# Cross-attention with a routed feed-forward: the output path by way of transposes in the auxiliary bank

## The chip, the cores and the metric

One core of one Trainium2 chip. The metric is the time of one execution of the program in microseconds (us); lower is better.

## What is computed

32 batches (B) of 100 queries (N) by 128 features (D). Each batch attends to 1444 context vectors with 16 heads of 8 features, then every row goes through one of 8 experts, chosen by its largest product with a centroid.

```python
xn = layernorm(x)                                   # (32, 100, 128)
q, k, v = xn @ wq.T, ctx @ wk.T, ctx @ wv.T         # split in 16 heads of 8
attn = softmax(q @ k.T * 8 ** -0.5)                 # per head, over 1444
x = x + (attn @ v) @ wo.T + bo
z = layernorm(x)
e = argmax(z @ centroids.T)
t = layernorm(z) * ln_g[e] + ln_b[e]
x = x + z + relu(t @ W1[e] + b1[e]) @ W2[e] + b2[e]
```

## The kernel before, in words

The program has two phases. In the first the 32 batches run one after another; each ends with its rows, normalized, written by an indirect transfer into the region of their expert. In the second, 32 tiles of 128 rows pass through the experts. The change touches the first phase alone.

In a batch the attention is 16 units of work. For each unit TensorE writes scores (`scores`, L1055) of 128 context positions by heads and queries into one of two sets of three PSUM banks, ScalarE takes exponentials (L501), and TensorE weighs the values with them (`weigh`, L1074). `weigh` adds up in one bank, `O_BANK`. Its stationary operand has 17 columns per head pair: two heads' eight features each, and a column of ones, whose result is the sum of the exponentials. Since stationary operands of pairs of heads are shared, each pair leaves 17 rows by 200 columns: the 200 are the queries of the first and of the second head, and each side has only its own half of the rows of use. Four pairs lie at partitions 0, 32, 64 and 96, and two such groups (`h`) side by side.

TensorE's order is written by hand. `batch` runs over pairs of units: scores two units ahead, then `weigh` of the pair; at the half steps between, `beside(slot)` issues small jobs by the table `SLOT`. Slots 2k and 2k + 0.5 stand between scores and weigh of a pair, 2k + 1 and 2k + 1.5 behind the weigh. The jobs are: V0 to V2 (values of the next batch), K0 to K2 (keys of the batch after that, L993), T (transpose of the normalized queries, L999), Q (their product with the query weight, L1004), O (product with the output weight, L1021), R0 (transpose of the new rows, L1028), R1 (product with the centroids, L1033), R2 (ranks within the experts, L1039 and L1040). All of them write one bank, `AUX_BANK`. Semaphore `aux_ps` counts jobs issued and done, `aux_free` counts jobs that VectorE has read out. Each job waits for the one ahead of it:

```python
pe.wait_ge(aux_free, n)
nc.tensor.matmul(ps[:, AUX_BANK, 0:N], wq_s[:, :], xnT[:, :], start=True, stop=True).then_inc(aux_ps, 1)
```

VectorE has its own order, also by hand (`batch` under `block.vector`). It reads each job out: `take_values` (L630, L637), `split_keys` (three bf16 terms, L616, L621, L624, the third term on POOL, L301), `query_stats`, `query_norm` (xn, L579), `add_bias` (L586), `residual` (x + product, L675), `take_xT` (xnT, L590), `row_variance`, `row_norm` (y_s, L688), `split_queries` (L601 to L605, where L602 writes qrest), `take_yT`, `choose`, `y_norm`, `place_rows`. A `Chain` makes the next instruction wait for the one before. Square roots (x_rstd, r_rstd, y_rstd) are POOL's.

The output of a batch is handled during the next one: `copy_out` (L645) copies the output bank to o_raw. `spread_sums` (L650) shuffles the row of sums over each 32 partitions, `pick` (L658, L659, twice) chooses each row's side, for sums and for values, by a mask, `invert` (L663) takes reciprocals of 128 by 200, `divide` (L669) multiplies. The result has features in partitions, with gaps; `output` multiplies it with a weight laid out with the same gaps, wox, in two accumulating products. POOL adds up sums and reciprocals over all batches (`check_sums`, L308, L309), and `judge_sums` at the end decides whether everything has to be done again in a safer way, which it does not for these inputs.

SP loads contexts and spreads the key and query terms (L427, L431) for the batch two ahead.

Of the kernel before, what the change touches and what calls it, by code (L numbers as in the profile page):

```python
# [22 lines left out]
ALU = mybir.AluOpType  # L23
# [5 lines left out]
H, HD = 16, 8  # L29
P = 128  # L30
# [26 lines left out]
def by_side(wT):  # L57
# [14 lines left out]
JOBS = ["V0", "V1", "V2", "K0", "K1", "K2", "O", "T", "Q", "R0", "R1", "R2"]  # L72
PREPARE = ["K0", "K1", "K2", "T", "Q"]

SLOT = {"V0": 0, "V1": 1, "V2": 2, "K0": 3, "K1": 5, "K2": 7, "O": 8.5, "T": 10, "Q": 11,
# [11 lines left out]
    "late": ["V0", "V1", "V2", "O", "R0", "R1", "R2"],  # L87
    "last": [n for n in JOBS if n[0] in "OR"],
    "after": ["O", "B0", "R0", "R1", "R2"],
# [33 lines left out]
def build(nc, x, ctxT, wqT, wkT, wvT, woT, wox, sides, bo, centT, pack, w2, b2, ident, rank, headmask, lower, ids, first_row,  # L123
          prefix, tile_row, pad_row, out):
    with ExitStack() as stack:
# [10 lines left out]
        wox_s = sb("wox_s", [P, 2, D])  # L136
        sides_s = sb("sides_s", [P, 2])
# [29 lines left out]
        ok_col = sb("ok_col", [P, 1])  # L167
        bok = sb("bok", [1, 1])
        s_inv, s_all, s_inv_all = (sb(n, [P, 2 * N]) for n in ("s_inv", "s_all", "s_inv_all"))
# [10 lines left out]
        class Carver:  # L180
# [4 lines left out]
            def __call__(self, shape, dt=F32):  # L185
# [10 lines left out]
                if len(names) > 1:  # L196
# [13 lines left out]
        o_raw, o_sum = (cut([P, 4 * N]) for _ in range(2))  # L210
        o_tmp, o_pick, s_pick, o_norm = (cut([P, 2 * N]) for _ in range(4))
# [19 lines left out]
                  ("pad", pad_s[:, :], pad_row), ("wox", wox_s[:, :, :], wox), ("sides", sides_s[:, :], sides),  # L231
# [3 lines left out]
                  ("tile_row", tile_row_s[:, :], tile_row), ("wo", wo_s[:, :], woT),  # L235
# [13 lines left out]
        o_copied, o_steps, o_ready = sems("o_copied o_steps o_ready")  # L249
# [16 lines left out]
        X_STEPS, R_STEPS, Q_STEPS, O_STEPS = 2, 8, 2, 6  # L266
# [15 lines left out]
        def _(pool):  # L282
# [41 lines left out]
            def store_rows(b, data, par, before):  # L324
# [8 lines left out]
                nc.gpsimd.tensor_tensor(y_rstd[:, :], y_var[:, :], half_s[0:N, :], ALU.pow).then_inc(y_std, 1)  # L333
                nc.gpsimd.tensor_copy(rows[par][:, 2 * D:2 * D + 1].bitcast(I32), ids_s[:, bass.ds(data, 1)])\
# [13 lines left out]
            def finish_rows(b, par, before):  # L348
                check_sums(b)
                row_norm(b)  # L350
                store_rows(b, b, par, before)
# [10 lines left out]
            with pool.Fori(0, B // 2 - 2) as i:  # L362
                prepare(i * 2 + 3, 1)
                finish_rows(i * 2, 0, i)
                prepare(i * 2 + 4, 0)
                finish_rows(i * 2 + 1, 1, i)
            prepare(B - 1, 1)
            for b in range(B - 4, B):
# [7 lines left out]
            with pool.If(unbounded):  # L376
                with pool.Fori(0, B // 2) as i:
                    for par in range(2):
                        query_norm(i * 2 + (B + par))
                        row_norm(i * 2 + (B + par))  # L380
                        store_rows(i * 2 + (B + par), i * 2 + par, par, i + B // 2)
# [168 lines left out]
        def _(dve):  # L550
# [9 lines left out]
            for k, (s, n) in enumerate([(pv_done, PSLOTS), (sc_ps, 2 * UNITS), (o_ready, 1), (g_v_ps, 1), (f_y_ps, 2),  # L560
# [80 lines left out]
            def copy_out(b):  # L641
                dve.wait_ge(pv_done, (b + 1) * UNITS + PSLOTS)

                dve.wait_ge(o_ready, b + 1)
                nc.vector.tensor_copy(o_raw, ps[:, O_BANK, 0:4 * N]).then_inc(o_copied, 1)  # L645

            def spread_sums(b):
# [4 lines left out]
                return link  # L652

            def pick(link, dst, src):

                both = src.rearrange("p (h s n) -> p h s n", h=2, s=2)
                tmp, d = (a.rearrange("p (h n) -> p h n", h=2) for a in (o_tmp, dst))
                link(nc.vector.tensor_scalar(tmp, both[:, :, 0, :], sides_s[:, 0:1], None, ALU.mult))  # L658
# [661 lines left out]
```

## Time and profile before

| | us |
|---|---|
| median of 3 runs | 1014.83 |
| lowest, highest | 1013.54, 1015.26 |
| the profiled execution, its own time | 1013.84 |
| its span in the profile | 1011.9 |
| TensorE busy (matmuls) | 915.8 |
| VectorE busy | 600.8 |
| ScalarE busy | 609.8 |
| POOL busy | 316.8 |

A busy time is the sum over one engine's instructions. An fp32 product shows as two records, a transpose as one; records of TensorE overlap their neighbours, so that a job's place in the stream is read from start to start. A figure in square brackets behind a row of a timeline is how long the engine sat idle ahead of it, and behind the arrow stands what ended that.

### The profile page before, as it was taken

Reading aid. Unit: us, or ns where it says so; the run is one execution under the profiler, and the core shown is the slowest. Engines: PE = TensorE matmul, PEld = TensorE weight load, DVE = VectorE, ACT = ScalarE, POOL = GpSimd, SP = SyncE. Lnnn points to the kernel's source line nnn. Section 1 sums busy time; section 2 is a strip of 40 time slices with the busy share of each in tenths; the row PEclk is TensorE's granted clock in tenths of the full one; section 3 lists DMA queues with packets and bytes.
Section 4 is the critical chain, followed back from the end, with each engine's and each line's share of the span. In section 5 each row is a group of like instructions: output and inputs, shape, how many; then the busy total and the mean of one; then the engine's idle time right before and its main releaser. Section 6 shows DMA issues by size and latency. Waiting matters only on the chain.

```text
span 1011.9 us, 31053 instructions
## 1 busy us (share of the span) xinstructions
PE 915.8 (90%) x11169; PEld 652.6 (64%) x11170; DVE 600.8 (59%) x1668; ACT 609.8 (60%) x642; POOL 316.8 (31%) x526
## 2 busy tenths in 40 slices
PE   4799999999999999999999999999999999935993
PEld 2466666666666666666666666666666667625883
DVE  5366666666666666666666666666666665342321
ACT  0456667666666666666666676666666667802551
POOL 3113333323333323232333333233322232131664
PEclk8799999999999999999999999999999999956997
DMA  6588544444455555554554444444555544504761
GB/s 176 131 186 237 125 114 112 114 112 114 110 122 127 127 127 127 127 119 110 123 126 119 114 112 114 113 113 110 126 127 127 127 99 99 131 6 136 205 199 36
DMA packets 81104, 126.00 MB, mean 125 GB/s; under 512 B 35170, under 2 KB 46637, under 8 KB 80940
## 3 DMA queue, kind: packets, MB, share of 16 engines
q1 hardware_dynamic: 76204, 117.27, 47.8%
q0 software_dynamic: 3136, 5.08, 1.8%
q10 hardware_dynamic: 1728, 3.18, 1.1%
q8 instruction: 22, 0.36, 0.2%
q14 instruction: 14, 0.11, 0.0%
HBM read 41.37 MB, written 8.68 MB: 49 GB/s over the span
## 4 chain that ended last, share of the span: by engine, by line
PE 66%; DVE 14%; POOL 7%; issue 6%; SPq 4%; DMA 2%; DVEq 0%; ACT 0%; POOLq 0%; ACTq 0%
PE ps L1074 24%; PE ps L1055 17%; PE ps L993 9%; PE ps L1012 9%; POOL out_x L389 3%; DVE arena L621 2%; DVE arena L616 2%; PE ps L1021 2%; POOL r_rstd L322 2%; POOL arena L386 1%; SPq L431 1%; SPq L427 1%; DVE y_s L688 1%; PE ps L1039 1%; PE ps L1028 1%
## 5 line engine op out<-in xcount | busy, mean ns | idle before, releaser
L501 ACT ACTIVATE arena<-ps 128x1200 f32<-128x1200 f32 x512 | 571.8, 1169 | 310.6 <-PE ps L1055 309.5
L1055 PEld LDWEIGHTS ps<-arena 96*128 96x128 bf16 x3072 | 264.6, 99 | 84.6 <-issue 69.0
L1055 PE MATMUL ps<-arena 96*128 96x200 bf16 x3072 | 309.3, 250 | 10.8 <-DMA arena<-arena 9.8
L1074 PE MATMUL ps<-arena 128*17 128x200 f32 x6144 | 315.4, 338 | 0.0
L301 POOL TENSOR_TENSOR arena<-arena 128x482 bf16<-128x482 f32 (+1 forms) x96 | 108.2, 1127 | 404.4 <-DVE arena L624 404.4
L1074 PEld LDWEIGHTS ps<-arena 128*17 128x17 f32 x6144 | 154.8, 97 | 92.4 <-issue 22.0
L1012 PE MATMUL ps<-wv_s,arena 128*128 128x128 f32 (+1 forms) x768 | 112.1, 287 | 0.0
L993 PE MATMUL ps<-arena,wk_s 128*128 128x482 f32 (+1 forms) x192 | 105.6, 635 | 6.7 <-DMA arena<-in_ctxT 6.1
L630 DVE COPY arena<-ps 128x512 f32<-128x512 f32 (+1 forms) x96 | 62.3, 649 | 79.9 <-PE ps L1012 76.4
L616 DVE CAST arena<-ps 128x482 bf16<-128x482 f32 (+1 forms) x96 | 63.2, 658 | 76.4 <-PE ps L993 69.7
L1012 PEld LDWEIGHTS ps<-wv_s,arena 128*128 128x128 f32 (+1 forms) x768 | 92.8, 189 | 14.9 <-DVE arena L630 10.4
L531 ACT ACTIVATE arena<-ps,arena 128x128 f32<-128x128 f32 x128 | 36.7, 367 | 71.9 <-PE ps L1227 70.8
L339 POOL DMA_INDIRECT y_dram<-row,slot_i x32 | 34.0, 1061 | 110.8 <-DVE slot_i L724 107.3
L621 DVE TENSOR_TENSOR arena<-ps,arena 128x482 f32<-128x482 f32 (+1 forms) x96 | 63.3, 659 | 8.7
L993 PEld LDWEIGHTS ps<-arena,wk_s 128*128 128x128 f32 x192 | 29.8, 194 | 38.9 <-issue 18.0
L663 DVE RECIPROCAL s_inv<-arena 128x200 f32<-128x200 f32 x32 | 44.3, 1385 | 0.1
L624 DVE CAST arena<-arena 128x482 bf16<-128x482 f32 (+1 forms) x96 | 39.6, 412 | 3.3
L389 POOL DMA_INDIRECT out_x<-arena x32 | 31.8, 992 | 28.2 <-POOL arena L386 26.1
L1227 PE MATMUL ps<-arena 128*128 128x128 f32 x256 | 36.5, 288 | 3.1 <-DVE arena L952 3.1
L1241 PE MATMUL ps<-w_s,arena 128*128 x256 | 36.0, 285 | 2.6 <-ACT arena L531 1.4
L1021 PE MATMUL ps<-wox_s,arena 128*100 128x128 f32 x128 | 22.1, 296 | 16.8 <-DVE arena L621 11.9
L1227 PEld LDWEIGHTS ps<-arena 128*128 128x128 f32 x256 | 32.9, 201 | 4.7 <-DVE arena L952 4.4
(107 smaller groups left out, 684.1 us busy)
## 6 DMA issues: line engine op xcount, KB each, us to landing
arena<-arena SPq DMA_DIRECT2D x192, 361.0 KB, 6.9
arena<-in_ctxT SPq DMA_DIRECT2D x32, 722.0 KB, 4.1
arena<-arena SPq DMA_DIRECT2D x384, 12.5 KB
arena<-in_pack SPq DMA_DIRECT2D x20, 259.0 KB, 2.9
arena<-y_dram SPq DMA_DIRECT2D x32, 128.5 KB, 2.2
arena<-in_pack ACTq DMA_DIRECT2D x12, 259.0 KB
y_dram<-pad_s SPq DMA_DIRECT2D x8, 385.5 KB, 5.1
w_s<-in_w SPq DMA_DIRECT2D x1, 2048.0 KB, 8.6
```

What stands on the lines that cost most here:

```text
L301: nc.gpsimd.tensor_tensor(kparts[par][:, 2, m0:m0 + mn], krest[j][:, 0:mn], kparts[par][:, 1, m0:m0 + mn], ALU.subtract).then_inc(k_split, 1)
L389: nc.gpsimd.indirect_dma_start(out.rearrange("b n d -> (b n) d"), bass.IndirectOffsetOnAxis(ap=y_t[j][:, 2 * D:2 * D + 1].bitcast(I32), ax ...
L501: nc.scalar.activation(probs[u % PSLOTS], ps[:, r:r + UB, 0:4 * N], ACT.Exp, scale=SCALE)\
L616: nc.vector.tensor_copy(parts[:, 0, m0:m0 + mn], kp).then_inc(k_steps, 1)
L621: nc.vector.tensor_tensor(krest[j][:, 0:mn], kp, parts[:, 0, m0:m0 + mn], ALU.subtract)\
L630: ins = nc.vector.tensor_copy(va[par][:, t0:t0 + whole, :, 0:VW - 1], ps[:, bank, 0:whole * D].rearrange("m (t p d) -> m t p d", t=whole, ...
L663: link(nc.vector.reciprocal(s_inv[:, :], s_pick))
L993: nc.tensor.matmul(ps[:, bank, 0:mn], wk_s[:, :], ctx_s[par][:, m0:m0 + mn], start=True, stop=True)\
L1012: last = nc.tensor.matmul(ps[0:mn, bank, k * D:(k + 1) * D], ctx_s[par][:, t * P:t * P + mn], wv_s[:, :], start=True, stop=True)
L1055: last = nc.tensor.matmul(ps[:, UB * (u % 2) + k, i * 2 * N:(i + 1) * 2 * N], ks[par][:, p, t * P:(t + 1) * P], qs[par][:, p, :], start=Tr ...
L1074: last = nc.tensor.matmul(ps[q:q + VW, O_BANK, c:c + 2 * N], va[par][:, t, p, :], probs[u % PSLOTS][:, k, i * 2 * N:(i + 1) * 2 * N], star ...
L1227: ins = nc.tensor.matmul(ps[:, HIDDEN[j % 2] + c // 2, (c % 2) * P:(c % 2 + 1) * P], w[:, c * P:(c + 1) * P], f_x[j % 2], start=True, stop ...
```

## The change

Only the output path of a batch is made anew. The raw output, features in partitions, is transposed in four pieces into the auxiliary bank (job OT), so that queries are in partitions and each head's sum is one element of a row. VectorE takes the 16 sums of a row, their reciprocals (100 by 16), and multiplies each head's eight values by its own, in two instructions (one per side). The result, 100 by 128, is transposed back (job OX), copied, and multiplied with the plain output weight in one product (job O). The shuffle, the picks, the wide reciprocal, the division, the weight wox and the masks go. `check_sums` and `judge_sums` work on 100 by 16. The table of slots, VectorE's order and POOL's order are written anew. The batch has 14 jobs in the auxiliary bank in place of 12.

```diff
-JOBS = ["V0", "V1", "V2", "K0", "K1", "K2", "O", "T", "Q", "R0", "R1", "R2"]
+JOBS = ["V0", "V1", "OT", "V2", "OX", "K0", "O", "K1", "K2", "T", "Q", "R0", "R1", "R2"]
...
-SLOT = {"V0": 0, "V1": 1, "V2": 2, "K0": 3, "K1": 5, "K2": 7, "O": 8.5, "T": 10, "Q": 11,
+SLOT = {"V0": 0, "V1": 1, "OT": 2, "V2": 3.5, "OX": 4.5, "K0": 5, "O": 7, "K1": 7.5, "K2": 9.5, "T": 11, "Q": 12,
         "R0": 12.5, "R1": 13.5, "R2": 14.5}
...
+            def batch(b, other, before):
+                last_part(b + 2, 1 - other, 0)
+                check_sums(b - 1)
+                last_part(b + 2, 1 - other, 1)
+                query_norm(b + 2)
+                row_norm(b - 1)
+                last_part(b + 2, 1 - other, 2)
+                add_rows(b - 1, other, before)
+                store_rows(b - 1, b - 1, other)
...
-                link(nc.vector.stream_shuffle(o_sum, o_raw, [2 * HD] * 32))
-                link(nc.vector.tensor_scalar(tmp, both[:, :, 0, :], sides_s[:, 0:1], None, ALU.mult))
-                link(nc.vector.scalar_tensor_tensor(out=d, in0=both[:, :, 1, :], scalar=sides_s[:, 1:2], in1=tmp,
-                                                    op0=ALU.mult, op1=ALU.add))
-                link(nc.vector.reciprocal(s_inv[:, :], s_pick))
-                nc.vector.tensor_tensor(o_norm, o_pick, s_inv[:, :], ALU.mult).then_inc(o_ready, 1)
+            def normalize(b, n):
+                link = Chain(dve, o_steps, b, O_STEPS)
+                both = ps[0:N, AUX_BANK, :].rearrange("n (c s t r) -> n c s t r", c=2, s=2, t=4)
+                heads = o_norm.rearrange("n (c t s d) -> n c t s d", c=2, t=4, s=2)
+                sums, inverse = (a[:, :].rearrange("n (c s t) -> n c s t", c=2, s=2) for a in (s_sum, s_inv))
                 dve.wait_ge(s_checked, b * 2 + 2)
+                dve.wait_ge(aux_ps, n + 1)
+                link(nc.vector.tensor_copy(sums, both[:, :, :, :, 2 * HD]))
+                link(nc.vector.reciprocal(s_inv[:, :], s_sum[:, :]))
+                for s in range(2):
+                    ins = nc.vector.tensor_tensor(heads[:, :, :, s, :], both[:, :, s, :, s * HD:(s + 1) * HD],
+                                                  inverse[:, :, s, :].unsqueeze(3).to_broadcast([N, 2, 4, HD]), ALU.mult)
+                    if s == 0:
+                        link(ins)
+                    else:
+                        ins.then_inc(aux_free, 1)
+            def take_oT(n):
+                dve.wait_ge(aux_ps, n + 1)
+                nc.vector.tensor_copy(oT, ps[:, AUX_BANK, 0:N]).then_inc(aux_free, 1)
...
                 if previous:
-                    rlink = residual(b - 1, b - 1, job(b, "O", kind))
+                    row_norm(b - 1, rlink)
                 if keys:
                     take_xT(job(b, "T", kind))
                 if previous:
-                    row_variance()
-                    row_norm(b - 1, rlink)
+                    y_variance()
                 if keys:
                     split_queries(b + 2, par, job(b, "Q", kind), half + 1)
...
-                pe.wait_ge(o_ready, b + 2)
-                for c in range(2):
-                    last = nc.tensor.matmul(ps[0:N, AUX_BANK, 0:D], o_norm[:, c * N:(c + 1) * N], wox_s[:, c, :],
-                                            start=(c == 0), stop=(c == 1))
+                nc.tensor.matmul(ps[0:N, AUX_BANK, 0:D], oT, wo_s[:, :], start=True, stop=True).then_inc(aux_ps, 1)
+            def turn_out(b, n):
+                pe.wait_ge(aux_free, n)
+                pe.wait_ge(o_copied, b + 2)
+                for g in range(4):
+                    last = nc.tensor.transpose(ps[0:N, AUX_BANK, g * P:(g + 1) * P], o_raw[:, g * N:(g + 1) * N], ident_s[:, :])
                 last.then_inc(aux_ps, 1)
+            def turn_back(n):
+                pe.wait_ge(aux_free, n)
+                nc.tensor.transpose(ps[:, AUX_BANK, 0:N], o_norm, ident_s[0:N, 0:N]).then_inc(aux_ps, 1)
```

How the order of instructions moves, at three places. The rows name line, operation, output and inputs; REGISTER_ALU and ISA are register and wait instructions.

First place: TensorE, around the output product O. Before, it stands between scores and weigh (a row is half a scores pair):

```order
L1050 REGISTER_ALU
L1055 MATMUL ps<-arena 128x200 x6
L1018 REGISTER_ALU
L1021 MATMUL ps<-wox_s,arena 100x128 x2
L1074 MATMUL ps<-arena 17x200 x12
```

Now it stands behind a weigh, and the next key chunk K1 follows at once:

```order
L1080 MATMUL ps<-arena 17x200 x12
L1015 REGISTER_ALU
L1016 MATMUL ps<-wo_s,arena 100x128
L989 REGISTER_ALU
L990 MATMUL ps<-arena,wk_s 128x482
```

Between O and the next job in the auxiliary bank lay a weigh and a scores group; now there is nothing.

Second place: TensorE, around T (the transpose of xn), Q (the product with wq_s) and R0 (the transpose of y_s). Before:

```order
L998 REGISTER_ALU
L999 MATMUL ps<-ident_s,xn 128x100
L1074 MATMUL ps<-arena 17x200 x12
L1003 REGISTER_ALU
L1004 MATMUL ps<-xnT,wq_s 128x100
L1050 REGISTER_ALU
L1055 MATMUL ps<-arena 128x200 x6
L1050 REGISTER_ALU
L1055 MATMUL ps<-arena 128x200 x6
L1026 REGISTER_ALU
L1028 MATMUL ps<-ident_s,y_s 128x100
```

Now:

```order
L995 REGISTER_ALU
L996 MATMUL ps<-ident_s,xn 128x100
L1056 REGISTER_ALU
L1061 MATMUL ps<-arena 128x200 x6
L1056 REGISTER_ALU
L1061 MATMUL ps<-arena 128x200 x6
L1000 REGISTER_ALU
L1001 MATMUL ps<-xnT,wq_s 128x100
L1032 REGISTER_ALU
L1034 MATMUL ps<-ident_s,y_s 128x100
```

A weigh group stood between T and Q and a scores group between Q and R0; now a scores group stands between T and Q, and Q and R0 are neighbours.

Third place: VectorE, around the addition of bo (the row x_s<-x_s,bo_s) and the copy of T to xnT. Before:

```order
L579 TENSOR_SCALAR xn<-x_s,x_mv,x_rstd 100x128
L586 TENSOR_TENSOR x_s<-x_s,bo_s 100x128
L279 REGISTER_ALU
L674 REGISTER_ALU
L675 ISA
L675 TENSOR_TENSOR x_s<-x_s,ps 100x128
L678 BN_STATS r_stats<-x_s 100x6
L279 ISA
L589 REGISTER_ALU
L590 COPY xnT<-ps 128x100
L683 BN_AGGR r_mv<-r_stats 100x2
L688 TENSOR_SCALAR y_s<-x_s,r_mv,r_rstd 100x128
```

Now:

```order
L590 TENSOR_SCALAR xn<-x_s,x_mv,x_rstd 100x128
L597 TENSOR_TENSOR x_s<-x_s,bo_s 100x128
L276 REGISTER_ALU
L695 TENSOR_SCALAR y_s<-x_s,r_mv,r_rstd 100x128
L698 BN_STATS y_stats<-y_s 100x6
L276 REGISTER_ALU
L600 REGISTER_ALU
L601 COPY xnT<-ps 128x100
L702 BN_AGGR y_mv<-y_stats 100x2
L608 REGISTER_ALU
```

Ahead of the copy to xnT stood the residual addition and its statistics; now the normalization of the rows (y_s) and the statistics of that stand there.

## Rows read from the trace of the kernel before

**Rows 1.** the page: busy time by engine (part 1), granted clock by fortieths (part 2)
```profile
PE 915.8 (90%) x11169; PEld 652.6 (64%) x11170; DVE 600.8 (59%) x1668; ACT 609.8 (60%) x642; POOL 316.8 (31%) x526
PEclk8799999999999999999999999999999999956997
```

**Rows 2.** instructions of line 1021, from 80 to 840 us: durations, first and last start
```profile
L1021 PE MATMUL ps<-wox_s,arena x116: 272/273/353, 82.5 to 836.3; 128*100 128x128 f32 x116
```

**Rows 3.** timeline of TensorE, one batch: start, us, engine line operation [idle before <-releaser]
```profile
451.15 1.20 PE L1055 MATMUL ps<-arena 96*128 96x200 bf16 x12
452.28 1.22 PE L1074 MATMUL ps<-arena 128*17 128x200 f32 x24
...
456.62 1.07 PE L993 MATMUL ps<-arena,wk_s 128*128 128x480 f32 x2
457.53 1.19 PE L1055 MATMUL ps<-arena 96*128 96x200 bf16 x12
459.14 0.68 PE L1021 MATMUL ps<-wox_s,arena 128*100 128x128 f32 x4 [0.41 <-DVE arena L621]
459.75 1.23 PE L1074 MATMUL ps<-arena 128*17 128x200 f32 x24
460.90 1.20 PE L1055 MATMUL ps<-arena 96*128 96x200 bf16 x12
461.94 0.25 PE L999 MATMUL ps<-ident_s,xn 100*128 100x100 f32 x1
462.12 1.22 PE L1074 MATMUL ps<-arena 128*17 128x200 f32 x24
463.27 0.47 PE L1004 MATMUL ps<-xnT,wq_s 128*128 128x100 f32 x2
463.57 1.20 PE L1055 MATMUL ps<-arena 96*128 96x200 bf16 x12
465.03 0.30 PE L1028 MATMUL ps<-ident_s,y_s 100*128 100x100 f32 x1 [0.26 <-DVE qrest L602]
465.27 1.23 PE L1074 MATMUL ps<-arena 128*17 128x200 f32 x24
```

**Rows 4.** timeline of VectorE, the same stretch of that batch
```profile
459.44 0.34 DVE L579 TENSOR_SCALAR xn<-x_s,x_mv,x_rstd 100x128 f32 x1
459.81 1.08 DVE L586 TENSOR_TENSOR x_s<-x_s,bo_s 100x128 f32 x1
461.13 0.29 DVE L675 TENSOR_TENSOR x_s<-x_s,ps 100x128 f32<-100x128 f32 x1 [0.23 <-DVE x_s L586]
...
462.23 0.26 DVE L590 COPY xnT<-ps 128x100 f32<-128x100 f32 x1 [0.49 <-PE ps L999]
...
463.52 0.34 DVE L688 TENSOR_SCALAR y_s<-x_s,r_mv,r_rstd 100x128 f32<-100x128 f32 x1 [0.93 <-POOL r_rstd L322]
...
464.72 0.26 DVE L602 TENSOR_TENSOR qrest<-ps,arena 128x100 f32<-128x100 f32 x1
```

**Rows 5.** timeline of TensorE, the batch before the last
```profile
859.77 0.60 PE L1021 MATMUL ps<-wox_s,arena 128*100 128x128 f32 x4
860.30 1.22 PE L1074 MATMUL ps<-arena 128*17 128x200 f32 x24
```

**Rows 6.** VectorE's groups by line and form: busy us, mean ns | idle before
```profile
L663 DVE RECIPROCAL s_inv<-arena 128x200 f32<-128x200 f32 x32 | 44.3, 1385 | 0.1
L721 DVE TENSOR_TENSOR place<-ps,run 100x8 f32<-100x8 f32 x32 | 5.3, 165 | 14.2 <-PE ps L1040 14.2
```

**Rows 7.** timeline of the end: last batch, and behind it
```profile
886.25 0.54 POOL L308 TENSOR_TENSOR s_all<-s_all,arena 128x200 f32<-128x200 f32 x1 [14.99 <-DMA y_dram<-pad_s]
...
895.97 0.57 DVE L645 COPY arena<-ps 128x400 f32<-128x400 f32 x1 [1.40 <-issue]
...
900.82 1.15 PE L1021 MATMUL ps<-wox_s,arena 128*100 128x128 f32 x4 [4.97 <-DVE arena L669]
```

More of the change, by code:

```diff
@@ L86 @@
     "middle": JOBS,
-    "late": ["V0", "V1", "V2", "O", "R0", "R1", "R2"],
+    "late": [n for n in JOBS if n[0] in "VOR"],
     "last": [n for n in JOBS if n[0] in "OR"],
-    "after": ["O", "B0", "R0", "R1", "R2"],
+    "after": ["OT", "OX", "O", "B0", "R0", "R1", "R2"],
     "again": ["T", "Q", "O", "R0", "R1", "R2"],
@@ L362, in _ @@
             with pool.Fori(0, B // 2 - 2) as i:
[L363 to L368, printed above, removed]
+                batch(i * 2 + 1, 0, i)
+                batch(i * 2 + 2, 1, i)
+            batch(B - 3, 0, B // 2 - 2)
+            for b in range(B - 3, B):
                 if b == B - 2:
@@ L766, in batch @@
                 if previous:
-                    invert(olink)
+                    take_oT(job(b, "OX", kind))
                 if keys:
                     split_keys(b + 2, par, 0, job(b, "K0", kind), half + 1)
+                    xlink = query_stats(b + 2, b + 2)
                 if previous:
-                    divide(None if values else job(b, "O", kind))
+                    rlink = residual(b - 1, b - 1, job(b, "O", kind))
                 if keys:
-                    xlink = query_stats(b + 2, b + 2)
                     split_keys(b + 2, par, 1, job(b, "K1", kind), half + 1)
                     query_variance()
+                if previous:
+                    row_variance()
+                if keys:
                     split_keys(b + 2, par, 2, job(b, "K2", kind), half + 1)
@@ L812, in _ @@
             prepare(1, "first", "a")
-            for name in ("x1", "rank", "run", "sides"):
+            for name in ("x1", "rank", "run"):
                 dve.wait_ge(loaded[name], 16)
@@ L824, in _ @@
             copy_out(B - 1)
-            dve.wait_ge(o_copied, B + 1)
-            olink = spread_sums(B - 1)
-            pick(olink, s_pick, o_sum)
-            invert(olink)
-            pick(olink, o_pick, o_raw)
-            divide(job(B, "O", "after"))
+            normalize(B - 1, job(B, "OT", "after"))
+            take_oT(job(B, "OX", "after"))
             rlink = residual(B - 1, B - 1, job(B, "O", "after"))
@@ L1151, in _ @@
             batch(B - 1, B // 2 - 1, 1, "last")
-            output(B - 1, job(B, "O", "after"))
+            turn_out(B - 1, job(B, "OT", "after"))
+            turn_back(job(B, "OX", "after"))
+            output(job(B, "O", "after"))
             pe.wait_ge(aux_free, job(B, "B0", "after"))
             pe.wait_ge(b_col, 1)
-            nc.tensor.transpose(ps[0:1, AUX_BANK, 0:P], ok_col[:, :], ident_s[:, :]).then_inc(aux_ps, 1)
+            nc.tensor.transpose(ps[0:1, AUX_BANK, 0:N], ok_col[:, :], ident_s[0:N, 0:N]).then_inc(aux_ps, 1)
             rowsT(B - 1, job(B, "R0", "after"))
@@ L1277 @@
     woT = lay(np.asarray(L0_xattn_wo).T)
-    wox = np.zeros((4, 32, 2, D), np.float32)
-    wox[:, 0:2 * HD] = woT.reshape(2, 4, 2 * HD, D).transpose(1, 2, 0, 3)
-    second = (np.arange(P) % 32 // HD == 1).astype(np.float32)
     pack = np.zeros((E, P, PACK), np.float32)
@@ L1295 @@
         "wqT": by_side(lay(np.asarray(L0_xattn_wq).T)), "wkT": by_side(lay(np.asarray(L0_xattn_wk).T)),
-        "wvT": lay(np.asarray(L0_xattn_wv).T), "woT": woT, "wox": wox.reshape(P, 2, D),
-        "sides": np.stack([1 - second, second], 1),
+        "wvT": lay(np.asarray(L0_xattn_wv).T), "woT": woT,
         "bo": lay(np.broadcast_to(np.asarray(L0_xattn_bo), (N, D))),
```

65 lines of the change are left out of this document (26 added, 39 removed).

## The prediction, written before the changed kernel ran

> **What bounds the kernel now.** The page's first part comes first: TensorE is busy 90% of the span, VectorE and ScalarE about 60% each, and the granted clock reads full speed over all of the middle [rows 1]. ScalarE's 609.8 us are 19.1 us for each of 32 batches. The product with the output weight starts first at 82.5 us, and its last record in the middle batches starts at 836.3 [rows 2], 0.4 behind the first of its four; 116 records are 29 batches of four, so a middle batch lasts (835.9 - 82.5) / 28 = 26.91 us. ScalarE fits in that with room, so TensorE's instruction stream sets the period: its work, plus the waits in it.
>
> Then the order of time on TensorE within one batch [rows 3]. I use distances from start to start, since the busy times overlap. Pairs of score groups (L1055) and weigh groups (L1074) alternate. Scores to weigh with nothing between is 1.13 us (451.15 to 452.28), weigh to scores 1.15 (459.75 to 460.90), so a bare pair is 2.28. Between them stand the small jobs, all of which write the one auxiliary bank: a job may start only when VectorE has read the last one out. There are three waits in a batch: 0.41 us ahead of the output product (for the last key chunk's subtraction), 0.26 ahead of the transpose R0 (for qrest), and a third for the one-hot rows ahead of R2, whose place and partners the change leaves alone. A hand-over costs what the pair of rows shows: T ends 462.19 and VectorE starts at 462.23 [rows 3, 4], 0.04 us; qrest ends 464.98 and R0 starts at 465.03, 0.05 us. If a full half pair stands between two jobs, this disappears in it. If two jobs stand in one gap, TensorE pays all of it, since its queue is in order.
>
> **The change part by part.** The order listings show where the jobs go: OT between scores and weigh of the second pair, V2 after that weigh, OX in the next pair, O and K1 together in one gap, K2 one pair later than before, T after the weigh that follows, and Q and R0 together in one gap.
>
> *The old output block goes.* In the stretch from K2's start to the weigh after R0, before is 456.62 to 465.27, 8.65 us [rows 3]. It holds two pairs and a scores group, the wait, O's four records, T, Q and R0.
>
> *The same stretch after.* K2's start is my zero. TensorE alone: scores at 0.91, weigh at 2.04, T at 3.19. T needs xn, which today starts 2.82 after K2 and ends at 3.16 (459.78) [rows 4]; with 0.05 for the hand-over T starts at 3.21, so no real wait. But take_xT now stands on VectorE behind add_bias and row_norm. The 1.08 us addition runs until 4.27 (460.89); then a gap that was 0.03 to 0.23 in like places (0.23 ahead of the 461.13 row), I take 0.1; y_s 0.34 and its statistics 0.29 (the 0.29 of L675), another such gap of 0.15, and the copy of xnT 0.26: it ends near 5.42, Q starts at 5.47. TensorE would be ready for Q at 3.21 + 0.18 + 0.06 + 1.04 = 4.49, so **a new wait of about 1.0 us**. Q's two records take 0.47, the hand-over 0.04, the cast and the subtraction 0.26 each with 0.03 between, and 0.05 back [rows 3, 4]: R0 starts 1.11 after Q, where a free stream would take 0.30, **0.8 us of wait**. The weigh follows 0.24 later, at 6.82. With the pair of 2.28 that now lies ahead of K2, 9.10 against 8.65: +0.45.
>
> *O and K1 in one gap.* The operands of O are long ready, so O starts at once. Its two records end about 0.51 later (Q's 0.47, and 28 more columns), VectorE starts at 0.55, the residual addition takes 0.29 [rows 4], K1 starts at 0.89. K0's split ends about half a microsecond before it, so VectorE is free. +0.89, of which 0.6 is wait.
>
> *OT.* Four records of 128x100 against 128x128, the form of L1021. Without a wait ahead these take 0.53 (859.77 to 860.30) [rows 5]. A transpose as T takes 0.25 alone, and puts 1.04 + 0.18 - 1.13 = 0.09 between the groups around it [rows 3]. So four are between 0.36 and, one after another, 1.00; I take 0.53, since the form is the same. On VectorE the sum copy is like L721's 0.17; the reciprocal today takes 1.385 us for 200 columns [rows 6], and by L721's fixed part (about 0.15) 6.2 ns a column, so 0.25 for 16; the two multiplications of 64 columns lie between L721's 0.17 and the 0.26 of 100 columns, 0.22. With gaps of 0.03 that is 0.95, and with 0.07 and 0.05 around it 1.07 to 1.1 after OT's last record gives way to the weigh. That weigh lasts 1.15, so V2 just starts in time, with next to nothing over. If each of the four took 0.29 or more, V2 would wait up to 0.3.
> The Trainium skill, "TensorE: Matmul & The Clock Gate", Part 4: PE-mode transpose, says a transpose takes about 275 ns inside a kernel. T's own 0.25 agrees for one alone; four end to end at that figure would be 1.10 instead of 0.53, and the sum below would be 17 us higher.
>
> *OX.* One transpose between scores and weigh, as T: 0.09. VectorE reads V2 out while a whole scores group (1.04) runs ahead of OX, and copies OX out (0.26, as xnT) while a weigh group runs ahead of K0. Both are hidden; without that cover the second would cost the two hand-overs, the transpose's own end and the copy, some 0.4 us.
>
> *VectorE* sheds the shuffle, four picks, the wide reciprocal and the division, some 4 us a batch. No TensorE wait of today hangs on these (they stand ahead of K0's split, and the next key job is a pair of groups away), so I cost them at nothing: this is the gain that the changed kernel has on an engine which does not set the period. On POOL, busy 31% of the span [rows 1], query_norm and row_norm now stand between the second and the third rest of a key chunk; both can run while VectorE still splits the last chunk, ahead of xn and y_s. No cost; if row_norm came late, Q would come late with it, since xnT is copied behind y_s. SP starts the operands of two batches on when the last scores of the batch are done, as today, and has a longer batch to land them. No cost.
>
> *Sum per middle batch:* 0.45 + 0.89 + 0.53 + 0.09 = 1.96 us, V1, V2 and rounding -0.06: **+1.9 us**, and 29 of these are +55.1 us.
>
> *The ends.* The batch before the last still runs values, so OT adds 0.5; in the last batch ScalarE and the pads' transfers hide all. Behind the last batch the chain is bare, at half clock (L1021's four records take 1.15 there against 0.60) [rows 5, 7]. From copy_out to O is 900.82 - 895.97 = 4.85 now; after: copy 0.57, OT 1.15, normalization 0.95, OX 0.40 (an estimate: T's 0.25 at half the clock), copy 0.26, four hand-overs 0.2: 3.55. That is -1.3, and O with two records -0.45. Six additions and comparisons over 200 columns become 16 wide, at 0.54 now [rows 7] and about 0.2 less each at the least: -1.2. Together -2.5.
>
> The profiled execution took 1013.84, so 1013.84 + 55.1 - 2.5 = **1066 us**. It lies 1.0 below the median of the runs shown (1014.83), so against that median 1067 would do as well; I keep 1066. About 0.2%, 2 us, is what a measurement of this kernel can tell from no change.
>
> **The rivals.**
> *Hand-overs that cost nothing (996 us, faster).* If TensorE never had to wait at the shared gaps, the K2 stretch would be 0.91 + 1.13 + 1.15 + 0.18 + 1.04 + 0.30 + 0.24 + 2.28 = 7.23, which is -1.42; O would add 0.27, OT 0.53, OX 0.09: -0.53 a batch, -15.4 in all, -2.5 at the end. It decides if K1 can start within 0.3 us of O, and Q within 1.04 of its scores. For it: VectorE has 4 us less to do. Against: the bank is one, and R0's 0.26 wait of today shows TensorE waiting although a whole scores group lay between. Chance 0.03.
> *Only the late xnT is wrong (1038 us).* If Q did not wait for VectorE's addition and row normalization, 0.98 a batch less: +0.9, 27 us. Against: VectorE is in order and the listing shows the two ahead. Chance 0.06.
> *The transposes and the normalization dear (1088 us).* OT 1.00 instead of 0.53 and V2 waiting 0.3: +0.77 a batch, +22 us. Chance 0.08.
> *The clock falls (about 1600 us).* Five transposes more a batch and idle stretches of up to 1 us could bring the clock to half in every batch. From full to half speed L1021's four records went from 0.60 to 1.15 [rows 5, 7], and a period of 27 us of TensorE work would near 50 us. Against: two transposes a batch and waits of 0.41 leave the clock at full [rows 1, 3]. Chance 0.02.
> The same page and part of the Trainium skill says that transposes don't count as busy time for the clock gate, which would bring this about; no row of this trace sets it apart.
> *It makes no difference that can be told* (waits that lie beside a limit I don't see). Chance 0.01.
>
> **How the numbers follow.** The forecast has 0.80. Its own bounds per batch: OT and OX -0.17 or +0.47, V2's wait 0 to 0.3, the two gaps on VectorE -0.1 to +0.15, the three hand-overs -0.1 to +0.15. That is 1.5 to about 2.6 a batch without all of the bad ends together: 1055 to 1087. To hold 8 in 10 with some weight on the rivals on both sides: 1050 to 1086. Faster by over 0.2%: 0.04 (the first rival, and a little for what I overlook); within: 0.02; slower: 0.94.
>
> **What would show it.** In the profile after: a period near 28.8 us; the wait ahead of Q for xnT near 1.0; R0 for qrest near 0.8; K1 for the residual near 0.6; V2 without a wait worth naming; OT's four records 0.53 to the weigh; VectorE's busy time down by some 90 us and TensorE's busy share below 90%; the clock still at full in the middle. It is wrong if the period stays under 27, if one of the three waits is missing, or if V2 waits as long as they do.

## The result, and the profile after

The changed kernel takes 1126.2 us, median of four executions (1124.0 to 1132.7), against 1014.6 before: a ratio of 1.111, 95% interval 1.106 to 1.116. The forecast was 1066, with a range up to 1086. The profiled execution took 1132.7, the longest of the four, with a span of 1130.9, 119.0 longer than the span before; the rows below are from it, so that they have to account for 119.0 us, where the medians are 111.6 apart.

First the page, busy time by engine and the granted clock, to be held against [rows 1]:

```profile
PE 1005.5 (89%) x11265; PEld 702.9 (62%) x11266; DVE 522.0 (46%) x1571; ACT 609.9 (54%) x642; POOL 289.7 (26%) x526
PEclk9898989989998989989999998998998989885998
```

VectorE is 79 us less busy and TensorE 90 us more, though by the prices of the trace before OT and OX bring (0.53 + 0.09) x 32 = 20 us. The second line points to the reason: where the line before has an unbroken run of 9s, this one has 8s scattered over its whole length. (Each digit is a mean over 28 us.) As means from 120 to 820 us (columns: stretch, its length, busy time of PE, PEld, DVE, ACT and POOL, each with its count, then granted clock, DMA share, GB/s), first before, then after:

```profile
120.00:820.00 700.00, 676.81 (x8639) 473.52 (x8638) 463.37 (x1275) 464.57 (x416) 216.73 (x365) 1.00 0.51 120
```

```profile
120.00:820.00 700.00, 655.02 (x7609) 449.20 (x7599) 348.13 (x1045) 405.00 (x364) 168.39 (x315) 0.92 0.46 105
```

The period of the middle batches comes from the first transposes of OT, the four records of line 1023:

```profile
L1023 PE MATMUL ps<-ident_s,arena x116: 270/272/277, 71.7 to 939.0; 128*100 128x128 f32 x116
```

116 records are again 29 batches; (938.6 - 71.7) / 28 = 30.96 us a batch, against 26.91 [rows 2]. That is +4.05, and 29 of these are 117.5 of the 119.0 us. What is left, +1.5, stands where the forecast had -2.5 for the ends. The batch before the last is part of that: its O starts 32.4 us behind the one ahead of it (947.21 to 979.60), where it was 23.9 (835.9 to 859.77), and TensorE's granted clock is 0.53 from 957 to 968. Not all batches are alike. From one OT to the next it is 30.2 us 16 times, 31.7 ten times and 33.2 twice. One of the short ones, on TensorE [rows 3]; the period runs from the V0 at 442.05 to that at 472.25:

```profile
446.24 0.60 PE L1023 MATMUL ps<-ident_s,arena 128*100 128x128 f32 x4
446.77 1.22 PE L1080 MATMUL ps<-arena 128*17 128x200 f32 x24
447.92 1.27 PE L1009 MATMUL ps<-wv_s,arena 128*128 128x128 f32 x8
449.12 1.20 PE L1061 MATMUL ps<-arena 96*128 96x200 bf16 x12
...
450.35 1.22 PE L1080 MATMUL ps<-arena 128*17 128x200 f32 x24
...
454.69 0.46 PE L1016 MATMUL ps<-wo_s,arena 128*100 128x128 f32 x2
455.64 1.07 PE L990 MATMUL ps<-arena,wk_s 128*128 128x482 f32 x2 [0.49 <-DVE x_s L682]
...
458.83 1.07 PE L990 MATMUL ps<-arena,wk_s 128*128 128x480 f32 x2
...
462.05 0.30 PE L996 MATMUL ps<-ident_s,xn 100*128 100x100 f32 x1
462.19 1.33 PE L1061 MATMUL ps<-arena 96*128 96x200 bf16 x12
464.24 0.47 PE L1001 MATMUL ps<-xnT,wq_s 128*128 128x100 f32 x2 [0.73 <-DVE xnT L601]
465.46 0.30 PE L1034 MATMUL ps<-ident_s,y_s 100*128 100x100 f32 x1 [0.76 <-DVE qrest L613]
465.70 1.81 PE L1080 MATMUL ps<-arena 128*17 128x200 f32 x24
467.44 0.51 PE L1039 MATMUL ps<-cent_s,yT 128*100 128x8 f32 x2
467.80 2.05 PE L1061 MATMUL ps<-arena 96*128 96x200 bf16 x12
469.68 0.26 PE L1045 MATMUL ps<-onehot,lower_s 100*100 100x8 f32 x2
...
472.25 0.97 PE L1009 MATMUL ps<-wv_s,arena 128*128 128x128 f32 x7
```

The new output path is about as cheap as worked out. OT's four records put 0.53 ahead of the weigh (446.24 to 446.77) and V2 follows 1.15 later without a wait. With OX in between, scores to weigh is 1.23 (449.12 to 450.35), 0.10 over the bare 1.13. O to K1 is 0.95. K2 to T is 3.22 (458.83 to 462.05), K2 to Q 5.41. Q to R0 is 1.22. The three waits stand there at 0.49, 0.73 and 0.76. Behind R0 comes what the sum did not have: weigh to R1 is 1.74 where it is 1.15 at full clock, and the scores group to R2 is 1.88 where it was 1.42 with a wait in it. From the weigh behind R0 to the next V0 is 6.55 us (465.70 to 472.25) against 5.38 before (465.27 to 470.65, with the same jobs). The rows of before:

```profile
466.62 1.19 PE L1055 MATMUL ps<-arena 96*128 96x200 bf16 x12
468.04 0.31 PE L1039 MATMUL ps<-onehot,lower_s 100*100 100x8 f32 x2 [0.23 <-DVE onehot L716]
...
470.65 1.08 PE L1012 MATMUL ps<-wv_s,arena 128*128 128x128 f32 x8
```

The granted clock, the last column but two in the view by stretches, says what happened in the changed kernel:

```profile
453.00:465.00 12.00, 10.49 (x125) 6.48 (x122) 8.31 (x21) 8.71 (x8) 6.13 (x12) 1.00 0.02 5
466.00:469.00 3.00, 3.00 (x34) 1.95 (x24) 1.00 (x7) 0.00 (x0) 0.00 (x0) 0.53 1.06 238
470.00:473.00 3.00, 3.00 (x45) 2.42 (x45) 1.29 (x6) 2.29 (x3) 1.06 (x1) 1.00 1.03 212
```

Ahead of the two waits the clock is at full, 2.4 GHz; just behind them TensorE is busy without a gap and the clock is at 0.53 of that, in fact at the lower level, 1.2 GHz, for nearly all of it; a few us later it is back. Counted in stretches of half a microsecond, this happens in every one of the 29 middle batches. In 26 of them it starts within 0.2 to 1.3 us behind the start of R0, and in the other three up to 0.25 us ahead of it, when the wait ahead of Q and most of that ahead of R0 are over; these three are the longest. Before, it happens in none. In the batches of 31.7 and 33.2 us it lasts longer.

On VectorE, the same place [rows 4]:

```profile
462.02 1.07 DVE L597 TENSOR_TENSOR x_s<-x_s,bo_s 100x128 f32 x1
463.13 0.35 DVE L695 TENSOR_SCALAR y_s<-x_s,r_mv,r_rstd 100x128 f32<-100x128 f32 x1
...
463.93 0.26 DVE L601 COPY xnT<-ps 128x100 f32<-128x100 f32 x1
...
464.85 0.26 DVE L612 CAST arena<-ps 128x100 bf16<-128x100 f32 x1 [0.58 <-PE ps L1001]
465.15 0.26 DVE L613 TENSOR_TENSOR qrest<-ps,arena 128x100 f32<-128x100 f32 x1
```

xnT is copied behind the addition of bo (1.07) and the row normalization, as the order listing said it would be, and Q starts 0.05 after it. The new instructions of the normalization [rows 6]:

```profile
L664 DVE COPY s_sum<-ps 100x16 f32<-100x16 f32 x32 | 5.6, 175 | 28.4 <-PE ps L1023 28.4
L665 DVE RECIPROCAL s_inv<-s_sum 100x16 f32<-100x16 f32 x32 | 8.1, 253 | 1.1
L667 DVE TENSOR_TENSOR arena<-ps,s_inv 100x64 f32<-100x64 f32 x64 | 14.4, 225 | 2.2
```

0.18 for the sums, 0.25 for the reciprocal, 0.23 for each multiplication: taken were 0.17, 0.25 and 0.22.

The end [rows 7]: POOL's sums, the last batch's copy of the output bank, its product O.

```profile
1007.30 0.22 POOL L305 TENSOR_TENSOR s_all<-s_all,s_sum 100x16 f32<-100x16 f32 x1 [15.31 <-DMA y_dram<-pad_s]
...
1016.34 0.57 DVE L654 COPY arena<-ps 128x400 f32<-128x400 f32 x1 [1.41 <-PE ps L1080]
...
1020.04 0.75 PE L1016 MATMUL ps<-wo_s,arena 128*100 128x128 f32 x2 [0.35 <-DVE arena L676]
```

0.22 against 0.54 for POOL's first sum; 1020.04 - 1016.34 = 3.70 from the copy to O, against 4.85, where 3.55 was forecast.

### The profile page after: what moved, and what is told of

Read it like the earlier page. It is cut to its first block, busy times and chain, and to the rows that moved or that the text cites. A ratio compares the mean times of both kernels' runs of the same rounds, so it can differ in the third digit from the quotient of the medians.

```text
span 1130.9 us, 31151 instructions
## 1 busy us (share of the span) xinstructions
PE 1005.5 (89%) x11265; PEld 702.9 (62%) x11266; DVE 522.0 (46%) x1571; ACT 609.9 (54%) x642; POOL 289.7 (26%) x526
## 4 chain that ended last, share of the span: by engine, by line
PE 70%; DVE 14%; issue 5%; POOL 4%; SPq 3%; DMA 2%; DVEq 0%; ACT 0%; POOLq 0%; ACTq 0%
PE ps L1080 25%; PE ps L1061 20%; PE ps L1009 9%; PE ps L990 9%; DVE x_s L597 3%; POOL out_x L400 2%; DVE arena L632 2%; DVE arena L627 2%; PE ps L1001 1%; PE ps L1023 1%; SPq L442 1%; PE ps L1039 1%; PE ps L1016 1%; SPq L438 1%; POOL arena L397 1%
## 5 line engine op out<-in xcount | busy, mean ns | idle before, releaser
L1061 PE MATMUL ps<-arena 96*128 96x200 bf16 x3072 | 345.6, 266 | 11.4 <-DMA arena<-arena 10.7
L1061 PEld LDWEIGHTS ps<-arena 96*128 96x128 bf16 x3072 | 287.6, 106 | 96.2 <-issue 79.2
L1080 PE MATMUL ps<-arena 128*17 128x200 f32 x6144 | 345.2, 361 | 0.0
L1080 PEld LDWEIGHTS ps<-arena 128*17 128x17 f32 x6144 | 161.5, 101 | 104.7 <-issue 40.9
L1252 PEld LDWEIGHTS ps<-w_s,arena 128*128 128x128 f32 x256 | 32.3, 197 | 4.2 <-issue 4.0
L1001 PE MATMUL ps<-xnT,wq_s 128*128 128x100 f32 x64 | 15.2, 319 | 21.5 <-DVE xnT L601 21.5
```

Source lines behind the costliest of these rows:

```text
L1061: last = nc.tensor.matmul(ps[:, UB * (u % 2) + k, i * 2 * N:(i + 1) * 2 * N], ks[par][:, p, t * P:(t + 1) * P], qs[par][:, p, :], start=Tr ...
L1080: last = nc.tensor.matmul(ps[q:q + VW, O_BANK, c:c + 2 * N], va[par][:, t, p, :], probs[u % PSLOTS][:, k, i * 2 * N:(i + 1) * 2 * N], star ...
L1252: last = nc.tensor.matmul(o, f_h[j % 2][:, c, :], w[:, c * D:(c + 1) * D], start=(c == 0), stop=(c == FC - 1))
```

## The experiments

The question was what brings the clock down. Each ratio is against the kernel before on the same chip, whose medians there were 1015.0 (runs 1 to 4), 1013.2 (runs 5, 7, 9 and 10) and 1012.8 (runs 6 and 8).

**1. R0 a weigh group away from Q.** The two waits no longer lie side by side.

```diff
-        "R0": 12.5, "R1": 13.5, "R2": 14.5}
+        "R0": 13, "R1": 14, "R2": 15}
```

> R0, R1 and R2 each half a pair later (slots 13, 14, 15), so that a weigh group stands between Q and R0. Theory W (in the changed kernel two waits close together, 0.73 us ahead of Q and 0.76 ahead of R0, bring the clock to half in every batch; take one away and it stays at full): the wait ahead of R0 goes, no stretch at half clock in the middle batches, period about 28.7 - 0.8 = 27.9 us, time about 1126 - 66 - 22 = 1038 us. Theory O (one wait of 0.7 in this place is enough): the period loses 0.8 us but stretches at half clock stay, 1085 to 1105 us. Theory X (the added transposes are what lowers the clock): half clock stays as often as now, about 1104 us.

Measured: 1042.2 us, ratio 1.028 (1.026 to 1.029). Who waited for whom on TensorE, from 120 to 800 us (columns: sum, times, longest), and the stretch from 120 to 820:

```profile
PE ps L1001 <- DVE xnT L601: 17.6, 24, 0.7
PE ps L990 <- DVE x_s L682: 11.7, 24, 0.5
```

```profile
120.00:820.00 700.00, 666.14 (x8377) 463.60 (x8376) 386.98 (x1151) 446.77 (x400) 187.27 (x350) 1.00 0.51 115
```

The wait ahead of R0 is gone, that ahead of Q still 17.6 / 24 = 0.73 us, and the clock is 1.00 over 700 us. The period is 27.99. The time is 4 us above theory W's 1038, and nothing else of it failed here. O and X fall: one wait of 0.73 ahead of Q, with one of 0.49 ahead of K1 nine microseconds earlier, lowers nothing, and all seven transposes are still there. Half a step of R0 in the table (R1 and R2 follow it) takes 1126.2 - 1042.2 = 84 us away.

**2. The addition of bo late**, so that xnT comes early.

```diff
                     query_norm(b + 2, b + 2)
-                    add_bias(b + 2, b + 2, xlink)
...
                     take_yT(job(b, "R0", kind))
+                if keys:
+                    add_bias(b + 2, b + 2, xlink)
```

> VectorE adds bo to x behind the copy of R0 to yT instead of ahead of the row normalization, so that xnT is copied some 1.1 us earlier. Theory W: the wait ahead of Q goes (0.73 us), that ahead of R0 stays (about 0.8), the clock stays at full, period about 28.0, time about 1039 us. Theory O: one wait of 0.8 still brings the clock down, 1085 to 1105 us. Theory X: as often at half clock as now, about 1105 us.

Measured: 1066.1 us, ratio 1.052 (1.050 to 1.053). None of the three numbers. The waits:

```profile
PE ps L1036 <- DVE qrest L613: 17.4, 23, 0.8
PE ps L1003 <- DVE xnT L601: 6.6, 23, 0.3
```

R0 waits 0.76 as before. The wait ahead of Q did not go, it shrank to 6.6 / 23 = 0.29. The reason is on VectorE and POOL:

```profile
431.72 1.13 POOL L298 TENSOR_TENSOR arena<-arena 128x480 bf16<-128x480 f32 x1 [0.42 <-DVE arena L635]
...
431.81 1.12 DVE L695 TENSOR_SCALAR y_s<-x_s,r_mv,r_rstd 100x128 f32<-100x128 f32 x1
...
435.50 0.28 DVE L597 TENSOR_TENSOR x_s<-x_s,bo_s 100x128 f32 x1
```

The addition, at 435.50, now takes 0.28 instead of 1.07. But y_s, which came to stand in its old place, takes 1.12 instead of 0.35. Both were slow beside the same POOL instruction, the subtraction for the third key chunk (here 431.72 to 432.85). In the kernel before it is

```profile
459.60 1.15 POOL L301 TENSOR_TENSOR arena<-arena 128x480 bf16<-128x480 f32 x1 [1.21 <-DVE arena L624]
```

which runs until 460.75 beside the addition from 459.81 to 460.89 [rows 4]. So the 0.8 us belonged to the place and not to the addition. The Trainium skill, "SBUF — State Buffer", SBUF: two separate sides, says that VectorE and GpSimd share one pair of ports, which the first of them to start holds for its whole instruction while the other is blocked; of VectorE's instructions this concerns those with two inputs in SBUF and those in a mode that uses two ports. The addition has two inputs in SBUF; in which mode y_s is made no run shows. The rows agree in time: each slow instruction starts just behind POOL's and ends within 0.15 us of its end.

The clock: with 0.29 and 0.76 it falls in 4 of the 29 batches. The periods are 28.6, and 29.75 in those four, so **one short stretch at half clock costs 1.15 us**. The two waits are the same in all 29, and the four are every seventh one, so the lengths of the waits do not settle alone in which batch the clock falls; what else does stays open.

**3. Products in place of transposes.** All seven of a batch.

```diff
-                nc.tensor.transpose(ps[:, AUX_BANK, 0:N], xn[:, :], ident_s[0:N, 0:N]).then_inc(aux_ps, 1)
+                nc.tensor.matmul(ps[:, AUX_BANK, 0:N], xn[:, :], ident_s[0:N, 0:N], start=True, stop=True).then_inc(aux_ps, 1)
```

> All seven transposes of a batch (T, R0, OX and the four of OT) as plain fp32 products with the identity, two records each instead of one, order and waits as in the changed kernel. Theory X (transposes are not counted as activity by the clock gate): clock at full in the middle, 1126 - 66 + 29 x 7 x 0.11 = about 1082 us. Theories W and O: half clock as often as now or nearly, the time grows by the added records and V2's wait, 1140 to 1160 us.

Measured: 1151.6 us, median of three executions, ratio 1.134 (1.130 to 1.139). A fourth, the one profiled, took 1164.6, and so its row can say that the clock fell and not how often it does in the others.

```profile
120.00:820.00 700.00, 657.64 (x7424) 457.94 (x7428) 333.39 (x995) 386.24 (x347) 159.21 (x298) 0.90 0.45 101
```

The clock's mean over the middle is 0.90 in that execution. Over their whole spans the other three have 0.905 to 0.915, where the four of the changed kernel have 0.903 to 0.911 and those of the first run 0.967 to 0.972: full clock did not come back. The time is in the range of theories W and O, 1140 to 1160, and not near X's 1082. The Trainium skill, "TensorE: Matmul & The Clock Gate", Part 4, has transposes not count as busy. By that rule this kernel should be faster than the changed one; it is slower, 1151.6 against 1126.2. Together with the first run, where the transposes stayed and the clock did not fall, the cause here is not that the jobs are transposes.

**4. Both edits at once**, R0 apart and the addition late.

> Both edits, R0 a weigh group behind Q and the addition of bo late. All theories but X: no wait over 0.5 us is left, clock at full, period about 28.7 - 1.5 = 27.2 us, time about 1017 us. Theory X: clock still at half as often as now, about 1083 us.

Measured: 1030.2 us, ratio 1.016 (1.014 to 1.017), with the clock at 1.00 from 120 to 820 us.

```profile
PE ps L1003 <- DVE xnT L601: 6.8, 24, 0.3
```

The forecast of 1017 missed mostly because 0.28 of Q's wait stayed, 8 of the 13 us, for the reason found in the second run. The hand-over from O to K1 costs its 0.49 as before. The period is 27.55. This is the best form of the new output path tried, and still 15 us behind.

**5 and 6. The old output path with the new neighbourhood.** If the waits are the cause, the kernel before must show it too. T, Q and R0 get the changed kernel's places (the K jobs and O move too), and xnT is copied behind the row normalization; in both, bo is added behind the residual addition, with a memset of one element (0.06 us) behind it. The second of the two adds a memset of 400 columns on VectorE to make the wait ahead of Q longer.

```diff
-SLOT = {"V0": 0, "V1": 1, "V2": 2, "K0": 3, "K1": 5, "K2": 7, "O": 8.5, "T": 10, "Q": 11,
+SLOT = {"V0": 0, "V1": 1, "V2": 2, "K0": 4, "K1": 6, "K2": 8, "O": 9.5, "T": 11, "Q": 12,
...
                     row_norm(b - 1, rlink)
                 if keys:
+                    nc.vector.memset(o_sum, 0.0)
+                    take_xT(job(b, "T", kind))
```

> The kernel before with its own output path, but with the changed kernel's neighbourhood of T, Q and R0: T and Q a half pair apart, R0 right behind Q, xnT copied behind the row normalization. No transpose is added. Theory W2 (close waits lower the clock: 0 batches of 29 with the waits ahead of Q and R0 at 0.73 and 0 us or less, 4 of 29 at 0.28 and 0.76, all at 0.73 and 0.76): if the wait ahead of Q is over 0.5 us, the clock is at half in most middle batches, period 28.5 to 30, time 1060 to 1105 us. Theory X2 (it takes the new output path, its transposes or its shorter jobs): full clock throughout, period near 28.2, time about 1052 us.

> The kernel before with its own output path and the changed neighbourhood of T, Q and R0, as in the run before of that kind (waits 0.39 and 0.76, half clock in 6 places of 29 batches), and a memset of 400 columns on VectorE ahead of the copy of xnT, some 0.35 to 0.43 us, so that the wait ahead of Q comes to about 0.75. Theory W2: with 0.75 and 0.76 the clock is at half in nearly all middle batches, as in the changed kernel, time 1080 to 1105 us. Theory X2 (the new output path is needed for that): half clock in a few batches as now, 1053 to 1058 us.

Measured: 1043.1 us (ratio 1.029, 1.027 to 1.031) without the memset, and 1085.4 us (1.070, 1.068 to 1.073) with it. First the waits of the one, then of the other:

```profile
PE ps L1029 <- DVE qrest L602: 18.2, 24, 0.8
PE ps L1005 <- DVE xnT L590: 9.3, 24, 0.4
```

```profile
PE ps L1030 <- DVE qrest L602: 17.4, 23, 0.8
PE ps L1006 <- DVE xnT L590: 15.1, 23, 0.7
```

```profile
120.00:820.00 700.00, 658.81 (x7904) 450.62 (x7896) 411.42 (x1207) 424.32 (x380) 196.36 (x330) 0.93 0.47 110
```

In the first, Q waits 9.3 / 24 = 0.39, and the clock falls six times: not the full clock throughout of X2, but the wait came out shorter than W2 asked for, so that its number did not apply. In the second, Q waits 0.66, and it falls in 19 of 29 batches. A memset of 0.39 us a batch, 12 us in all, costs 42. From one O to the next it is 28.0 us in nine batches, 29.1 or 29.2 in four, and 30.7 or 30.8 in fifteen: again 1.15 for a short fall, and 2.7 for a longer one. The time is within theory W2's 1080 to 1105. No part of the new output path is in either kernel. X2 falls.

**7 and 8. O later, alone and with one long wait.** O half a pair later and the addition of bo late (as in the second run) in the kernel before; then Q moved next to R0 as well.

```diff
-SLOT = {"V0": 0, "V1": 1, "V2": 2, "K0": 3, "K1": 5, "K2": 7, "O": 8.5, "T": 10, "Q": 11,
+SLOT = {"V0": 0, "V1": 1, "V2": 2, "K0": 3, "K1": 5, "K2": 7, "O": 9, "T": 10, "Q": 11,
```

> The kernel before with O half a pair later (slot 9) and the addition of bo behind the copy to yT. By the same sum (a wait goes if a group of TensorE stands in its place): the waits of 0.41 ahead of O and 0.26 ahead of R0 go, period 26.91 - 0.67 = 26.24, time 1015 - 19 = 996 us. Rival (VectorE's order only shifts the wait elsewhere): 1005 to 1016 us.

> The run with O later, and Q moved next to R0 (slot 12), so that R0 waits about 0.76 us for the split of Q, with no wait ahead of Q. Theory W2: a single wait of this length leaves the clock at full; 29 x 0.5 us more than the run with O later, 1012 us. Rival (0.76 alone is enough): 1030 us or more, with stretches at half clock.

Measured: 997.5 us (ratio 0.984, 0.983 to 0.986), and with Q at slot 12 1014.8 us (1.002, 1.001 to 1.003). The first lies beside its forecast of 996 by luck: of the two waits that were to go, only O's did, and R0's 0.26 stayed in all 26 batches between 120 and 800 us. The period fell by 0.58 (26.91 to 26.33) and not by 0.67. O's wait was 0.41 as the view counts it, but 0.57 from start to start: scores to O took 1.61 [rows 3], where scores to T takes 1.04. The second has a period of 26.95, 0.62 more, where 0.5 was forecast:

```profile
PE ps L1030 <- DVE qrest L602: 18.9, 25, 0.8
```

```profile
120.00:820.00 700.00, 673.73 (x8624) 471.49 (x8612) 438.72 (x1272) 463.86 (x416) 215.15 (x364) 1.00 0.51 119
```

A wait of 18.9 / 25 = 0.76 us ahead of R0 in every batch, none ahead of Q, and full clock. With the first run, where 0.73 stood ahead of Q alone, this says that **neither wait does it alone; the two side by side do**. One wait as long as both together was not run, so these runs do not tell two waits from one of their summed length.

**9. Relief on VectorE alone.** The wide reciprocal becomes a copy; the outputs are not normalized.

```diff
-                link(nc.vector.reciprocal(s_inv[:, :], s_pick))
+                link(nc.vector.tensor_copy(s_inv[:, :], s_pick))
```

> The kernel before with the wide reciprocal replaced by a copy of the sums (the outputs are not normalized): 1.06 us a batch less on VectorE. Theory: relief on VectorE alone is worth nothing, 1015 us within 2 us, all three waits unchanged. Rival (VectorE's work behind the output path holds TensorE up): up to 1.06 a batch less, 985 to 1010 us.

Measured: 1011.9 us, ratio 0.999 (0.998 to 1.000).

```profile
L663 DVE COPY s_inv<-arena 128x200 f32<-128x200 f32 x32 | 7.9, 247 | 0.1
```

247 ns instead of 1385, 1.14 us less on VectorE in each of 32 batches, 36 us in all, and the kernel gains 1.3 us. The distance from one output product to the next stays at 26.9, and the three waits of TensorE with it. Behind the last batch, where the reciprocal stands on the path once, the copy of the output bank to O takes 3.71 instead of 4.85, which is 1.14 of the 1.3.

**10. A version that beats both.** The run with O later, R2 half a pair later too, and the update of the row counts moved ahead.

```diff
-        "R0": 12.5, "R1": 13.5, "R2": 14.5}
+        "R0": 12.5, "R1": 13.5, "R2": 15}
...
                 link(nc.vector.tensor_tensor(place[:, :], ps[0:N, AUX_BANK, 0:E], run[:, :], ALU.add))
+                nc.vector.tensor_tensor(run[:, :], run[:, :], ps[0:N, AUX_BANK, E:2 * E], ALU.add).then_inc(aux_free, 1)
```

> As the run with O later, and R2 half a pair later (slot 15) with the update of the running row counts moved ahead, so that the bank is read out at once: the third wait, 0.23 us, goes as well: period 26.0, time about 989 us. Rival: V0 of the next batch waits instead, 996 us or more.

Measured: 988.1 us, ratio 0.975 (0.974 to 0.977), for a forecast of 989, with a period of 26.02. The wait ahead of R2 went, as forecast. One wait of TensorE is left in the middle:

```profile
PE ps L1030 <- DVE qrest L602: 6.7, 26, 0.3
```

This is the 0.26 ahead of R0, which the forecast had counted as gone, so here too a part of the agreement is luck.

The waits and the falls side by side (mean wait in us between 120 and 800 us; of the 29 middle batches, those with a stretch at half clock). The third run, profiled in its longest execution, is left out:

| kernel | ahead of Q | ahead of R0 | falls |
|---|---|---|---|
| before | 0 | 0.26 | 0 |
| one wait (8) | 0 | 0.76 | 0 |
| R0 apart (1) | 0.73 | 0 | 0 |
| both edits (4) | 0.28 | 0 | 0 |
| bo late (2) | 0.29 | 0.76 | 4 |
| old path (5) | 0.39 | 0.76 | 6 |
| old path, memset (6) | 0.66 | 0.76 | 19 |
| the change | 0.73 | 0.76 | 29 |

## Why the prediction was wrong

The step that failed is the clock. The sum holds TensorE at full clock in all middle batches and has no term for a fall; the rival "the clock falls" was given 0.02, on the ground that two transposes a batch and waits of 0.41 left the clock at full; and its price was that of a kernel at half clock throughout, about 1600 us. What the runs show in its place lies between: the clock falls for a few microseconds in each of the 29 batches and comes back, which costs 56 us. So the rival's direction was there, its trigger was taken from the transposes and from the length of an idle stretch where it is two waits side by side, and its price had no middle.

The rest of the sum, point by point:

- *The period without the clock.* The batch of 30.20 has 6.55 - 5.38 = 1.17 in the slow stretch, so its own work and waits are 29.03. The second run gives the same from another side: 28.6 with Q's wait at 0.29, and 0.44 more for 0.73 is 29.04. Forecast 28.8, +1.9 on 26.91; measured +2.1. Times 29 this is 62 us where 55 were forecast.
- *The clock.* 30.96 - 29.03 = 1.93 a batch, 56 us. 62 + 56 = 118 of the 119.0 us. This is the term that was missing. The executions differ by 9 us among themselves; that the number of longer stretches does this is likely, but only one of them has a trace. Without the clock the same sum gives 1013.84 + 62 - 2.5 = 1073, inside the stated range.
- *K2 to Q:* forecast 5.47, measured 5.41. The wait ahead of Q was priced at 1.0 and is 0.73 as the view counts it; the scores group ahead of it counts as busy for 1.33, 0.3 more than the 1.04 after which the next job could have started, so the start is what to compare: from that group's start to Q's it is 2.05, 1.01 over the 1.04 of a group with nothing to wait for.
- *Q to R0:* 1.11 forecast, 1.22 measured: VectorE starts the cast 0.61 behind Q's start and not 0.51.
- *O to K1:* 0.89 forecast, 0.95 measured, by the same shape of hand-over.
- *OT, OX, normalization:* 0.53 forecast and measured; no wait ahead of V2; 0.10 for OX between groups, 0.09 forecast. The Trainium skill's 275 ns for a transpose ("TensorE: Matmul & The Clock Gate", Part 4), taken four times end to end, would have been 1.10 by that estimate; the trace decides for 0.53.
- *VectorE's relief at nothing:* borne out by the ninth run, which takes 36 us from VectorE and gains 1.3.
- *The ends:* 1.15 saved from the copy to O, 1.3 forecast. In all, what lies outside 29 middle periods came to +1.5 where -2.5 was forecast, the batch before the last with its fall of the clock among it.

The rival of free hand-overs had 0.03; both waits of a shared gap are there in full. Of "what would show it", the three waits were there (0.73, 0.76 and 0.49 for 1.0, 0.8 and 0.6), and so were OT's 0.53, V2 without a wait, and less work for VectorE (79 us less, 90 forecast). "The clock still at full in the middle" was wrong, and with it the period (30.96 for 28.8) and the time. None of the signs that it named for being wrong came (a period under 27, a wait missing, V2 waiting); the clock stood only among what would bear it out.

## What to carry to other kernels

When two jobs share one buffer on an engine that sets the period, a piece of its own work has to stand between them: a hand-over without it cost 0.5 to 0.8 us here, 29 times over. Two such waits next to each other cost more than their sum, because the clock falls behind them; move one of them by a single group and only its own length is left to pay. In a forecast, a clock has more cases than full and half throughout: find where the engine idles twice in a row, and price one short stretch at half clock there.

## What was not expected of the hardware

- Waits of 0.73 and 0.76 us, 0.5 us of work between them, in an engine busy for 89% of the span, bring TensorE from 2.4 to 1.2 GHz right behind them, in 29 batches of 29; either one alone never did. The Trainium skill, "TensorE: Matmul & The Clock Gate", A second HAM failure mode, describes a kernel whose small gaps between groups of products make the clock swing; the table above agrees. What exactly the chip adds up was not settled: beside 0.76 ahead of R0, the runs vary the wait ahead of Q from 0 to 0.73, and the wait ahead of K1 nine microseconds earlier, 0.49, was in all runs of the new path and was not varied (the old path, which falls too, has 0.3 ahead of O in its place). A single wait as long as both together was not run either, and in the second run the same two waits bring the clock down in every seventh batch alone.
- One short fall costs 1.15 to 1.17 us; batches where it lasts longer cost 1.5 and 3.0 us more (31.7 and 33.2 against 30.2).
- An instruction of VectorE between 0.28 and 0.35 us takes 1.07 to 1.12 when it starts just behind POOL's subtraction, and which of them that is changes with the order.
